# Tree feed-forward preparation: coefficients sorted by matmuls with the permutation matrix, only own rows sent through memory

### What does this kernel compute?

```python
x = x + _L3_ffn_ref(_layernorm(x, axis=-1)[None], w1s, b1s, w2s, b2s)[0]

def _L3_ffn_ref(x, w1s, b1s, w2s, b2s):
    ...
    for _ in range(DEPTH + 1):          # DEPTH = 7
        all_nodes.append(current)
        score = jnp.einsum('td,td->t', flat_x, w1s[current]) + b1s[current]
        all_logits.append(score)
        choice = ((jnp.sign(score) + 1.0) / 2.0).astype(jnp.int32)
        current = current * 2 + choice + 1
    path_weights = jax.nn.gelu(jnp.abs(logits), approximate=False)
    for i in range(DEPTH + 1):
        nodes_i = all_nodes[i]
        t_i = jnp.einsum('td,tdo->to', flat_x, w2s[nodes_i]) + b2s[nodes_i]
        out = out + t_i * path_weights[:, i][:, None]
```

### Which lines change?

The coefficients no longer go through memory: two groups of matmuls with `PERM` as the moving operand give them sorted and transposed at once (`COS`), 128 and then 127 nodes. Only the own rows and the row's number (257 columns in place of 512) are scattered and read back, and the read is now issued by POOL behind its scatters, in two parts of 120 and 5 partitions, in place of one by SP. On PE the places come ahead of the counts, and the matmuls for `XT` ahead of the transposes and of the bias product; the copies of the transposed coefficients (`COT`) go from DVE to ACT, and DVE forms the own rows ahead of `SO`.

```diff
--- before.py
+++ after.py
@@ -71,7 +71,7 @@
     slots = {tag: nc.dram_tensor(tag + "slots", (MAXB * BS, D), F32).ap() for tag in ("moe0_", "moe2_")}
 
 
-    rows_by_leaf = nc.dram_tensor("rows_by_leaf", (N, 2 * D), F32).ap()
+    rows_by_leaf = nc.dram_tensor("rows_by_leaf", (N, D + 1), F32).ap()
 
     with ExitStack() as ctx:
         def sb(name, shape, dt=F32):
@@ -255,7 +255,7 @@
         TM = view(3072, [P, NT, D])
         COT = view(4352, [128, 2, N])
         CXI = view(5632, [P, NT, 512])
-        CXS = view(8192, [P, NT, 512])
+        CXS = view(8192, [P, NT, D + 1])
         SO = view(10752, [128, NT, 2, STEPS])
         CL = view(1792, [P, NT, STEPS])
         placei = view(13500, [P, NT], I32)
@@ -272,7 +272,7 @@
         tcnt = view(13596, [1, NT], I32)
         LB = view(13900, [P, NT, LEAVES], BF16)
         GB = view(14220, [P, NT, LEAVES], BF16)
-        COS = view(14540, [128, NT, 2, P])
+        COS = view(14540, [128, 2, N])
         tl = view(15820, [P, NT, LEAVES])
         lid = view(16460, [P, 2, NT])
         PERM = view(16500, [P, NT, N])
@@ -487,8 +487,6 @@
                 experts("moe2_", 1, "L2_ffn_w1", "L2_ffn_w2", "L2_ffn_b2")
             if stop > 7:
 
-                sp.wait_ge(sem("tree_rows_stored"), 16 * NT)
-                sp.dma_start(CXS, rows_by_leaf.rearrange("(t p) d -> p t d", p=P)).then_inc(sem("tree_rows_in"), 16)
                 tree_weights(sp, 0)
             if stop < 8:
 
@@ -586,17 +584,20 @@
                 experts("moe2_", 1)
             if stop > 7:
 
-                pool.wait_ge(sem("tree_operands"), 9)
+                pool.wait_ge(sem("tree_operands"), 8)
                 for t in range(NT):
                     pool.indirect_dma_start(
                         out=rows_by_leaf, out_offset=bass.IndirectOffsetOnAxis(ap=placei[:, t:t + 1], axis=0),
-                        in_=CXI[:, t, :], in_offset=None).then_inc(sem("tree_rows_stored"), 16)
+                        in_=CXI[:, t, NODES:2 * D], in_offset=None).then_inc(sem("tree_rows_stored"), 16)
+                pool.wait_ge(sem("tree_rows_stored"), 16 * NT)
+                for p0, p1 in ((0, SPLIT), (SPLIT, P)):
+                    pool.dma_start(CXS[p0:p1], rows_by_leaf.rearrange("(t p) d -> p t d", p=P)[p0:p1]).then_inc(sem("tree_rows_in"), 16)
 
                 for t in range(NT):
                     pool.wait_ge(sem("x_final"), t + 1)
                     pool.indirect_dma_start(
                         out=out, out_offset=bass.IndirectOffsetOnAxis(ap=sid[:, t:t + 1], axis=0),
-                        in_=CXS[:, t, D:2 * D], in_offset=None).then_inc(sem("out_stored"), 16)
+                        in_=CXS[:, t, 1:D + 1], in_offset=None).then_inc(sem("out_stored"), 16)
                 pool.wait_ge(sem("out_stored"), 16 * NT)
 
 
@@ -797,18 +798,23 @@
                 act.wait_ge(sem("tree_staged"), 2)
                 act.activation(CXI[:, :, 0:NODES], CXI[:, :, 0:NODES], ACT.Gelu).then_inc(sem("tree_staged"), 1)
 
-                act.wait_ge(sem("tree_products"), 9)
                 for k in range(KD):
+                    act.wait_ge(sem("tree_products"), 5 + k)
                     for bank, c0, c1 in bank_pair(3 + 2 * k):
                         last = act.copy(XT[:, k, c0:c1], PS[:, bank, 0:c1 - c0])
+                    last.then_inc(sem("tree_staged"), 1)
+                act.wait_ge(sem("tree_products"), 8)
+                for o in range(2):
+                    act.copy(COT[0:128 - o, o, 0:500], PS[0:128 - o, 2 * o, 0:500])
+                    last = act.copy(COT[0:128 - o, o, 500:N], PS[0:128 - o, 2 * o + 1, 0:P])
                 last.then_inc(sem("tree_staged"), 1)
-                act.wait_ge(sem("tree_products"), 11)
-                for j in range(0, 2 * NT, 4):
-                    n = min(4, 2 * NT - j)
-                    last = act.copy(COS[:].rearrange("p t o n -> p (t o n)")[:, j * P:(j + n) * P], PS[:, 5 + j // 4, 0:n * P])
-                last.then_inc(sem("tree_staged"), 1)
-                for t in range(NT):
-                    act.wait_ge(sem("tree_products"), t + 12)
+                for o in range(2):
+                    act.wait_ge(sem("tree_products"), 11 + 2 * o)
+                    for bank, c0, c1 in bank_pair(3 + 2 * o):
+                        last = act.copy(COS[0:128 - o, o, c0:c1], PS[0:128 - o, bank, 0:c1 - c0])
+                    last.then_inc(sem("tree_staged"), 1)
+                for t in range(NT):
+                    act.wait_ge(sem("tree_products"), t + 14)
                     act.copy(CL[:, t, :], PS[0:P, t, 0:STEPS]).then_inc(sem("tree_staged"), 1)
                 tree_weights(act, 1)
 
@@ -1242,18 +1248,6 @@
                     last = rowprod(yslot(t, 4)[:, 0:NODES], w1T, t, n=slice(0, NODES))
                 last.then_inc(sem("tree_products"), 1)
 
-                pe.wait_ge(sem("tree_operands"), 2)
-                for o in range(2):
-                    for t in range(NT):
-                        last = pe.matmul(PS[:, 7, o:o + 1], TM[:, t, o * 128:o * 128 + 128], ones[:, 0:1],
-                                         start=(t == 0), stop=(t == NT - 1), skip_group_check=True)
-                last.then_inc(sem("tree_products"), 1)
-
-                pe.wait_ge(sem("tree_operands"), 4)
-                pe.matmul(PS[:, 7, 2:3], earlier[:, 0:128], cnt16[:, 0:1], start=True, stop=True, skip_group_check=True)
-                pe.matmul(PS[:, 7, 3:4], earlier[:, 128:256], cnt16[:, 0:1], start=True, stop=False, skip_group_check=True)
-                pe.matmul(PS[:, 7, 3:4], earlier[:, 256:384], cnt16[:, 1:2], start=False, stop=True, skip_group_check=True).then_inc(sem("tree_products"), 1)
-
                 pe.wait_ge(sem("tree_operands"), 3)
                 for t in range(NT):
                     place = PS[0:P, 5 + t // 4, (t % 4) * LEAVES:(t % 4) * LEAVES + LEAVES]
@@ -1264,13 +1258,40 @@
                     last = pe.matmul(place, upper_b[0:P, 0:P], LB[:, t, :], start=False, stop=True, skip_group_check=True)
                 last.then_inc(sem("tree_products"), 1)
 
+                pe.wait_ge(sem("tree_operands"), 2)
+                for o in range(2):
+                    for t in range(NT):
+                        last = pe.matmul(PS[:, 7, o:o + 1], TM[:, t, o * 128:o * 128 + 128], ones[:, 0:1],
+                                         start=(t == 0), stop=(t == NT - 1), skip_group_check=True)
+                last.then_inc(sem("tree_products"), 1)
+
+                pe.wait_ge(sem("tree_operands"), 4)
+                for k in range(KD):
+                    for bank, c0, c1 in bank_pair(3 + 2 * k):
+                        for t in range(NT):
+                            last = pe.matmul(PS[:, bank, 0:c1 - c0], XNk[:, t, k, :], PERM[:, t, c0:c1],
+                                             start=(t == 0), stop=(t == NT - 1), skip_group_check=True)
+                    last.then_inc(sem("tree_products"), 1)
+
                 pe.wait_ge(sem("tree_operands"), 5)
+                pe.matmul(PS[:, 7, 2:3], earlier[:, 0:128], cnt16[:, 0:1], start=True, stop=True, skip_group_check=True)
+                pe.matmul(PS[:, 7, 3:4], earlier[:, 128:256], cnt16[:, 0:1], start=True, stop=False, skip_group_check=True)
+                pe.matmul(PS[:, 7, 3:4], earlier[:, 256:384], cnt16[:, 1:2], start=False, stop=True, skip_group_check=True).then_inc(sem("tree_products"), 1)
+
+                pe.wait_ge(sem("tree_operands"), 6)
+                pe.wait_ge(sem("tree_staged"), 4)
                 for o in range(2):
                     for t in range(NT):
                         last = pe.transpose(PS[0:128 - o, 2 * o + t // 4, rows(t % 4)], CXI[:, t, o * 128:o * 128 + 128 - o], ident[0:P, 0:P])
                 last.then_inc(sem("tree_products"), 1)
 
-                pe.wait_ge(sem("tree_operands"), 6)
+                pe.wait_ge(sem("tree_staged"), 6)
+                for t in range(NT):
+                    for o in range(2):
+                        last = pe.matmul(yslot(t, 0), COT[0:128 - o, o, rows(t)], b2s[0:128 - o, o, :], start=(o == 0), stop=(o == 1))
+                last.then_inc(sem("tree_products"), 1)
+
+                pe.wait_ge(sem("tree_operands"), 7)
                 for o in range(2):
                     pe.matmul(PS[:, 7, 8 + o * NT:8 + o * NT + NT], upper_b[:], present_b[:, o, :], start=True, stop=(o == 0), skip_group_check=True)
                     if o:
@@ -1279,18 +1300,10 @@
                     last = pe.matmul(PS[:, 7, 20:20 + NT], ones_b[:], present_b[:, o, :], start=(o == 0), stop=(o == 1), skip_group_check=True)
                 last.then_inc(sem("tree_products"), 1)
 
-                pe.wait_ge(sem("tree_operands"), 8)
-                for t in range(NT):
-                    for o in range(2):
-                        last = pe.matmul(yslot(t, 0), COT[0:128 - o, o, rows(t)], b2s[0:128 - o, o, :], start=(o == 0), stop=(o == 1))
-                last.then_inc(sem("tree_products"), 1)
-
```

(84 more changed lines are left out.)

### What does the profiler show before the change?

How to read it: one execution, slowest core, us unless ns; L and a number is a source line. 1 busy time by engine, 2 the same in 40 slices (tenths; PEclk the granted TensorE clock), 3 DMA queues, 4 the chain that set the end, 5 groups by cost and what they waited for, 6 DMA issues and landing times.

```text
span 1054.2 us, 17753 instructions
## 1 busy us (share of the span) xinstructions
PE 830.0 (79%) x4323; PEld 690.4 (65%) x4323; DVE 476.6 (45%) x1385; ACT 245.5 (23%) x710; POOL 263.1 (25%) x253
## 2 busy tenths in 40 slices
PE   4958999889999829947987686299933856699997
PEld 3748886767896618835864465188822654588886
DVE  5038643256555541225658435312135471155554
ACT  2315321279871203320021121022221110100000
POOL 2048887058887040031000000400040002000000
PEclk9979999999999858976998888589975968799999
DMA  5956555356443039930000000399920002499995
GB/s 183 221 175 171 156 135 151 95 145 177 129 109 87 1 94 320 312 101 19 1 1 1 0 1 1 115 313 318 333 81 10 1 0 87 143 301 310 307 305 183
DMA packets 121934, 147.42 MB, mean 140 GB/s; under 512 B 38601, under 2 KB 87402, under 8 KB 121891
## 3 DMA queue, kind: packets, MB, share of 16 engines
q1 hardware_dynamic: 66929, 83.62, 25.0%
q0 software_dynamic: 27360, 27.76, 10.6%
q10 hardware_dynamic: 27602, 35.54, 10.6%
HBM read 120.13 MB, written 26.52 MB: 139 GB/s over the span
## 4 chain that ended last, share of the span: by engine, by line
PE 56%; POOL 12%; DVE 10%; DMA 7%; issue 7%; ACT 3%; DVEq 2%; ACTq 1%; SPq 0%; POOLq 0%; PEldq 0%
PE PS L843 22%; POOL arena L578 7%; PE PS L1049 6%; PE PS L1038 6%; PE PS L889 5%; PE PS L899 4%; PE PS L1067 4%; POOL arena L557 2%; POOL moe_slots L547 2%; DMA relation_table<-arena 1%; DMA arena<-rows_by_leaf 1%; DVE bst L1357 1%; DMA moe_slots<-XN,slot 1%; PE PS L1145 1%; ACT arena L670 1%
## 5 line engine op out<-in xcount | busy, mean ns | idle before, releaser
L578 POOL DMA_INDIRECT arena<-relation_table,GI x160 | 195.7, 1223 | 136.5 <-issue 136.5
L843 PE MATMUL PS<-arena,XT 128*125 128x256 f32 x768 | 171.2, 386 | 9.0 <-DMA arena<-in_L_ffn_w2s 4.5
L843 PEld LDWEIGHTS PS<-arena,XT 128*125 128x125 f32 x768 | 145.7, 191 | 33.9 <-issue 10.1
L889 PE MATMUL PS<-arena 125*125 125x313 bf16 x720 | 128.0, 307 | 9.9 <-ACT arena L670 6.3
L1522 DVE TENSOR_SCALAR arena<-io,EF 125x625 bf16<-125x625 f16 x180 | 78.3, 435 | 74.8 <-PE PS L899 31.2
L889 PEld LDWEIGHTS PS<-arena 125*125 125x125 bf16 x720 | 91.1, 139 | 31.0 <-ACT arena L670 12.3
L1977 DVE SCALAR_TENSOR_TENSOR arena<-PS,arena 125x256 f32<-125x256 f32 x152 | 73.5, 484 | 75.4 <-PE PS L843 68.0
L899 PE MATMUL PS<-arena 125*125 x360 | 100.2, 394 | 3.2 <-DVE arena L1528 2.1
L670 ACT ACTIVATE arena<-arena,WP 125x125 bf16<-125x125 f32 x270 | 84.7, 391 | 17.8 <-DVE arena L1524 16.4
L547 POOL DMA_INDIRECT moe_slots<-XN,slot x20 | 23.8, 1192 | 228.2 <-DVEq L1642 222.7
L1038 PE MATMUL PS<-arena 128*128 128x128 f32 x576 | 75.0, 286 | 5.2 <-DVE arena L1668 5.2
(11 more groups left out here) (378 smaller groups left out, 945.2 us busy)
## 6 DMA issues: line engine op xcount, KB each, us to landing
arena<-in_L_ffn_w SPq DMA_DIRECT2D x42, 512.0 KB, 5.8
arena<-in_L_ffn_w2s SPq DMA_DIRECT2D x76, 256.0 KB, 4.2
arena<-in_L_ffn_w2s ACTq DMA_DIRECT2D x76, 256.0 KB, 4.2
arena<-in_L_ffn_W SPq DMA_DIRECT2D x30, 512.0 KB, 5.4
relation_table<-arena ACTq DMA_DIRECT2D x40, 240.0 KB
moe_slots<-zrow SPq DMA_DIRECT2D x54, 128.0 KB
arena<-moe_slots SPq DMA_DIRECT2D x36, 128.0 KB, 4.2
moe_slots<-arena ACTq DMA_DIRECT2D x36, 128.0 KB, 5.4
```

The lines of the kernel that those rows point to most:

```text
L578: pool.indirect_dma_start(out=MSG[:, c, :], out_offset=None, in_=tables[layer], in_offset=bass.IndirectOffsetOnAxis(ap=GI[:, c:c + 1], axi ...
L843: last = pe.matmul(dst, XT[:, k, rows(t)], w[:, k, :] if n is None else w[:, k, n], start=start and k == 0, stop=stop_ and k == KD - 1, sk ...
L889: last = pe.matmul(PS[0:P, bank, 0:c1 - c0], OHB[:, b, i, 0:P], OHS[:, b, c0:c1], start=False, stop=False, skip_group_check=True)
```

### How long did it take before?

| what | value |
|---|---|
| time, median of 3 runs | 1056.29 us (1055.27 to 1056.35) |
| the profiled execution's own time | 1055.98 us |
| its span | 1054.2 us |
| scores reach DVE | 844.00 us |
| leaf mask for the places ready on DVE | 853.1 us |
| last matmul of the places (L1264) ends | 858.8 us |
| own rows ready for the scatter (L1958) | 873.6 us |
| five scatters issued on POOL | 873.90 to 881.1 us |
| last scatter landed | 886.55 us |
| first matmul of the node loop (L843) | 913.09 us |
| last addition of the loop ends, then the last store | 1047.5 us, 1054.2 us |

### What did the forecast say?

The prediction took the order of the preparation as the bound; 45 us of mostly PE work from 862.3 start the loop at 907.3, 5.8 us earlier, plus perhaps 1 us from the clock: 1049.6 us, between 1046.5 and 1053.5.

### Faster or slower?

Change in run time: -0.29%.

The changed kernel takes 1053.2 us against 1056.12 us, medians of 20 runs each; the ratio is 0.9971, 95% interval 0.9962 to 0.9981. That is 3.1 us (2.0 to 4.0) faster. The profiled execution of the changed kernel took 1051.87 us, with a span of 1050.1 us.

What follows compares the result with a forecast made beforehand.

Steps and rivals of the forecast that it cites:

- an earlier start of the node loop: Preparation: with the reload off the coefficients' path, the loop starts at 907.3 us, 5.8 us earlier.
- a full clock in the loop's first matmuls: Start of the node loop: PE's first matmuls at full clock give perhaps 1 us more.
- The chain of PE's work: Preparation, from the permutation matrix near 862.3 us: a new path nearly all PE, 45 us to the loop's start.
- Halves of the coefficients: Preparation on PE: each half of the nodes takes as many matmuls as half the sorted features, 5.35 us each.
- bias products: Preparation on PE, before the first coefficient half: twenty matmuls at the loop's 224 ns, 4.5 us.
- node numbers: Preparation on PE, between the two coefficient halves: 4.5 us.
- coefficients in loop order: End of preparation on PE: 4.5 us instead of 6.65, since PE no longer comes out of a pause.
- The starts of nodes, the transposes and their copies: Preparation: 0.3 us for the starts of nodes, 3.2 us for ten transposes and ACT's copies.
- the start of the sorted features: Preparation on PE: sorted features take 10.7 us plus 1.5 for a slow start of the clock.
- The own rows: Scatter and reload: ready near 884 us, landed by 909, before PE's eight result slots fill near 914; shouldn't hold the loop.

### Why the direction was right and the size was not

The forecast was 1049.6 us, 6.7 us faster than before: 5.8 us from an earlier start of the node loop, and about 1 us more from a full clock in the loop's first matmuls. Measured were 1053.2 against 1056.12 us, ratio 0.9971 (0.9962 to 0.9981), so 3.1 us, and 0.9966 (0.995 to 0.9982) in a second set of runs, 3.6 us. Faster was right; the size was off by a factor of two.

**The main cause of the gain.** The sorted coefficients no longer wait for a scatter and a reload. In the kernel before the reload took 12.23 us on the chain of waits and let PE idle; in the changed kernel PE makes the sorted coefficients itself, in two groups of 5.5 us, and the preparation (from the scores' arrival on DVE to the loop's first product) took 63.5 and 64.6 us in two traces against 69.1 and 69.2. Two variants of the changed kernel show what the parts give. With the coefficients and all 512 columns put back through memory, and only the new order of the work kept, the preparation took 79.5 us and the kernel 1068.78 us, 12 us more than before: the order by itself is a loss. With only the transfer of the own rows put back as it was (all 512 columns, one load by SP), while PE still makes the coefficients, it took 69.7 us and the kernel 1058.82 us: the matmuls alone no more than pay for the order, and only with the smaller transfer beside them is the kernel faster than before, which took 1056.59 us beside these two. So the parts are, in preparation and put in one after the other: order -10.4, coefficients by matmul +9.7, narrow and split transfer of the own rows +5.1, together 4.5 us. This is by the changed kernel's second trace, which has the same length of the sorted features (13.4 us) as the variant with the wide transfer; in the variant of the order alone they took 12.2, so the first two parts may be 1.2 us larger each, with opposite signs.

**The chain of PE's work was summed rightly, in part by misses that cancel.** The forecast had the first product of the loop at 907.3 us from the durations of like matmuls; it came at 906.75 in a trace where the scores were 0.8 us earlier. Halves of the coefficients (5.35 forecast, 5.5 measured), bias products (4.5, 4.6), node numbers (4.5, 4.48) and coefficients in loop order (4.5, 4.6) fit. The starts of nodes, the transposes and their copies took 2.7 us where 3.5 were allowed, and that made up for a wait of 0.5 us ahead of the node numbers that had no term. The coefficients in loop order took 6.65 us before, as PE then came out of a pause and ran at first at granted clock 0.50; in the changed kernel the clock was 1.00 from 867 to 902 us.

**A term that was sized too small: the start of the sorted features.** 1.5 us were allowed for a slow clock there. Measured with that start, the sorted features took 12.38 us in one trace of the changed kernel, 13.44 in the second, and 13.4, 13.4 and 12.2 in three variants with the same code there, against 10.68 in the kernel before, where PE came to them at work and at full clock: 1.5 to 2.8 us more. The two lengths have two histories. In the trace with 12.38 the clock had been at 0.50 since about 848 us, through the matmuls of the places and the counts, and came back at about 865; PE's pause ahead of the features was only 0.8 us. In the trace with 13.44 the clock was back at about 858.4 us, the counts took 2.5 us instead of 4.4, PE then paused 2.7 us for the permutation matrix, and the clock fell again in that pause, to rise at about 868.7. In the kernel before a slow stretch of the same kind fell on the bias products instead (6.6 us, in the changed kernel 4.6). Where the sorted features took the longer time, as in the second trace, the preparation gained 4.5 to 4.7 us instead of the 5.8 forecast.

**The step that failed: the full clock in the loop's first matmuls.** It was to give 1 us. The new order keeps PE at work up to 903 us, but the loop still waits for its first matrix behind a pause of 3.85 us, as before (3.8 us). The clock was still 1.00 at the end of that pause in three of the four traces of the two kernels as they are, before and changed, and fell within 0.6 us of the first product; in the fourth, the changed kernel's first trace, it fell 0.7 us ahead of it. It was back 6.1 and 3.8 us after the first product in the two traces of the changed kernel, 4.0 and 3.8 us in those of the kernel before. The loop took 136.3 and 134.1 us, before 134.3 and 133.6. So nothing was gained there, and 1.2 us were lost on the mean of two traces each (135.2 against 133.95): by an estimate from these lengths some 0.7 us to the longer slow stretch of one trace, and some 0.5 to a wait for a matrix some 39 to 66 us into the loop (1.1 and 0.6 us changed, 0.7 and none before). As one kernel's two loops differ by up to 2.2 us, and two variants of the changed kernel took 134.3 and 133.8 us for theirs, it stays open how much of this 1.2, if any, belongs to the change. With seven extra matmuls of 256 columns put ahead of the loop, both kernels entered it at full clock with their matrix buffers full, and the loop took 131.4 us in both: what a loop takes beyond that comes from the low clock and the empty buffers at its start and the waits that follow from them, which these runs don't separate. The Trainium skill, "TensorE: Matmul & The Clock Gate", section "HAM oscillation — how this bites in real kernels", describes PE waiting for a DMA and the next burst of matmuls then running at the lower clock. The traces agree for the pauses of 3.8 us, with 0.50 in the matmuls behind each of them; the waits of 0.6 to 1.1 us within the loop left the clock at 1.00.

**A cost that was left out: the tail.** From the last product to the end of the span the changed kernel took 7.1 to 7.2 us in three traces, the kernel before and the variants that send all 512 columns 6.8 to 6.9 in five. The own rows now start at the second column of a row of 257 elements. The 0.2 to 0.3 us go with that layout in every trace, but that it is their cause was not tried by itself.

Together, by the means of two traces each: 5.1 us of preparation, less 0.3 of tail and 1.2 of loop. Preparation, loop and tail sum to 210.2 and 209.7 us before and 206.9 and 205.8 changed, a mean difference of 3.6 us, inside both measured intervals (2.0 to 4.0, and 1.9 to 5.3 us).

**The own rows.** The forecast let them land as late as 909 us without harm, as only DVE's first addition needs them. They landed at 900.1. The conclusion was right but the reason wasn't: with the wide transfer back, the reload was still under way when the first node matrix was asked for, and that matrix took 8.10 us instead of 2.64; the rows themselves were there at 914.29, ahead of the loop's first product at 915.72. A transfer with slack by its reader can still cost by what it shares its way with. The Trainium skill, "DMA: Bandwidth & Descriptors", section "Why a DMA increments its semaphore by 16 and not by 1", says that a transfer uses the largest number of engines, up to 16, that divides its slowest dimension; by that 125 partitions run on 5 engines. The trace of before agrees: DMA share 0.30 at 118 GB/s from 892 to 898.8 us. Half the bytes in parts of 120 and 5 partitions landed 5.8 us after their issue, where the whole took 12.23; while they moved, from 895.5 to 898 us, the DMA share was 0.87 to 1.05.

### What carries over to other kernels?

Take a round trip through memory off the chain when an idle PE can make the same product, but then walk the new chain to its end: the wait that comes next (here the 3.8 us from the last coefficient product to the loop's first, most of it a load that the loop itself releases) keeps its price and its slow clock. When a gain is a fraction of a per cent, compare stages between traces, and take two traces of each kernel: the scores, ahead of the change, came anywhere from 843.1 to 846.8 us. Ask of every transfer with slack what is issued next on its queue and engines, not only who reads it.

### What was not expected of the hardware?

- The clock at the loop's start: in three of the four traces of the two kernels as they are the whole pause was still granted 1.00 (3.76 us of it in the changed kernel's second trace), and the slow stretch came after work had begun again. The clock was back 3.8 to 6.1 us after the first product, behind pauses of the same length.
- A fall of the clock was not averted by work that began before it. With the seven extra matmuls put into the pause PE was at work again after 2.85 us, in both kernels, and the clock still fell some 1.3 us later (from 910.7 us on in the changed kernel) and stayed at 0.50 until about 914.
- Extra matmuls put behind sixteen semaphore increments on PE began 2.43 us after the last wait ended. Two increments are 0.15 us apart in the chain of waits (the first at 903.34, the second at 903.49 us), so sixteen would take an estimated 2.4 us; in the plain kernels this would hide in the wait for the first matrix.
